# A delta-rule attention layer with its small products in 32- and 64-row tiles of the array

## The chip, the cores and the metric

The kernel runs on the 8 cores of one Trainium2 chip. Each core works on 8 of the 64 sequences, and no core waits for another. The metric is the time on the device, in microseconds (us), of the slowest core.

## What is computed

Three layers follow each other, each added to x: cross attention to a context, a gated delta-rule attention, and a feed-forward layer in quantised numbers. The change touches the second alone. For 16 heads of 128 and 32 tokens a sequence it is, cut short:

```python
q = l2norm(short_conv(h @ Wq, conv_q)) * SCALE      # 4 taps along the tokens, then silu
k = l2norm(short_conv(h @ Wk, conv_k))
v = short_conv(h @ Wv, conv_v)
g = -exp(A_log) * softplus(h @ Wf1 @ Wf2 + dt_bias)  # one decay for each group of 16 of the 128 rows
beta = sigmoid(h @ Wb)
for t in tokens:
    S = S * exp(g[t])
    err = k[t] @ S
    S = S + outer(k[t], beta[t] * (v[t] - err))
    o[t] = q[t] @ S
y = rmsnorm(o * silu(h @ Wg + bg)) * norm_w
x = x + y @ Wo
```

## The kernel before

The loop over tokens is not run. For each sequence and head the products of all keys with all keys and all queries are formed, each of the 8 groups of 16 rows apart, multiplied by the decay between the two tokens, and added up over the groups. That gives two 32 by 32 matrices for each of 128 pairs of sequence and head. A triangular solve turns them into one mixing matrix, and the output is the mixing matrix times the values.

**Blocks and steps.** `delta_attention` works in eight blocks of two heads (K8 = 8, index k) through a loop of steps s. Each engine runs through the same loop and takes block s minus a lag for each kind of work, so the order on each engine is written out by hand. A block of keys and queries passes through:

- `project_qk` (TensorE, line 1180 in `project`): a projection of 8 machine matmuls of 256 columns for queries and one for keys. An f32 matmul of the code is two pairs of weight load and matmul on the engine, so the counts in the rows are twice those of the code.
- `last_taps` (ScalarE, L1366) and `add_taps` (VectorE, L1478): the convolution, the last tap as a copy out of PSUM, the others as six multiply-adds. Then silu (L1392).
- ScalarE makes four masked copies of the keys (L1400, `kx`, by `amask`: group g of each half of the 128 rows) and copies keys and queries to two halves of a zeroed buffer (L1405, `kq2`), and squares the queries (L1408).
- `products` (TensorE, L1201): for each of four quarters q of a block, four matmuls of the code with 128 rows, 128 columns of weights and 128 columns streamed. The result is 128 rows (4 groups by 32 tokens) by 512.
- `spread_decays` (TensorE, L1172 for the first block, L1174 for the others) repeats the decays over the rows, and `scan_decays` (VectorE, L1488) multiplies them up along the tokens.
- `decayed` (VectorE, L1500) multiplies products by decays, `add_halves` (GpSimd, L990) adds the two halves, `sum_halves` (TensorE, L1212, 32 columns of weights, four column tiles) adds over the groups, `gram_out` (ScalarE, L1357) copies the sums out, and SyncE sends them through DRAM to the layout of the solve (L1087, L1080).
- Square sums of the queries (TensorE, L1281): four matmuls of the code a block, with 128 by 128 weights and one column.

**Decays.** They are made once for all blocks, in three bf16 parts. SyncE writes each part to DRAM (L1067) and reads it back in another layout (L1072). There are 9 such reads, three copies of three parts, into 72 rows of `decay`. The weights in `spread` are nonzero in the first 24 of these rows only. Behind the reads SyncE issues the loads of the output, value and gate weights (L1074, L1076).

**Values, gates and solve.** The values go through the same convolution (`value`, `convolve_values`), silu (L1423) and a transpose (L1243), and the gates through a projection and silu (L1431). `solve` on VectorE is a chain of 62 dependent small steps (L1028, L1032) with a few before and three products that give the mixing matrix (L1041). For the values from block 4 on, two solve steps are placed behind each of the six taps; what is left follows at the end. SyncE and ScalarE place the mixing matrices as blocks on the diagonal of `bd` through DRAM (L1093, L1055). TensorE runs 26 bf16 matmuls (L1319) after the second of the three parts of the mixing matrix and before it waits for the placing.

**Outputs.** For each block: mixing times values (TensorE, L1326), a copy out (ScalarE, L1439), the gate (GpSimd, L1140), a square (ScalarE, L1385), square sums (TensorE, L1266), and the output projection (TensorE, L1254), which VectorE scales and adds to x (L1510).

## Time and profile before

| | us |
|---|---|
| median of 3 runs | 397.86 (397.14 to 398.83) |
| the profiled execution | 396.67 |
| its slowest core, first to last instruction | 394.9 |
| the other cores | 388.6 to 394.0 |
| TensorE busy | 338.7 (86%) |
| VectorE busy | 253.3 (64%) |
| ScalarE busy | 209.6 (53%) |
| GpSimd busy | 190.6 (48%) |

The rows of the trace count time from the first instruction of the slowest core. The second layer runs from about 188 to 370 us. A row of a timeline is a run of like instructions of one engine: its start, the time to the end of its last one, engine, line, operation, what it writes and reads, the count, and in brackets how long the engine had been idle before it and who ended that. PE is TensorE's matmuls, PEld its weight loads, DVE is VectorE, ACT ScalarE, POOL GpSimd, SPq and ACTq the queues of SyncE and ScalarE on which DMAs are issued. An engine is only as important as what waits for it in that stretch, so the shares above say little by themselves.

### The profile page before, as it was taken

The page shows a single profiled execution, that of the slowest core. Times are in us where ns is not written, and L with a number is a line of the kernel's source. Part 1 is how long each engine was busy: PE and PEld are TensorE (multiplying, and loading weights), DVE is VectorE, ACT ScalarE, POOL GpSimd, SP SyncE. Part 2 cuts the span into 40 slices and gives each one's busy share as a digit, 9 for nine tenths or more (in the row PEclk, how much of TensorE's full clock was granted, in tenths as well). Part 3 has the DMA queues.
Part 4 walks back from the last instruction along what each step waited for, and adds up shares of the span by engine and source line. Part 5 has one row for each costly group of instructions (what it writes and reads, how often), then busy time and mean ns, then how long its engine had stood idle before and what let it go on. Part 6 is the DMA issues. An engine that isn't in the chain of part 4 may idle for free. (4 is left out here: it accounts for less than half of the span.)

```text
span 394.9 us, 5158 instructions; the slowest of 8 cores (388.6 to 394.9 us)
## 1 busy us (share of the span) xinstructions
PE 338.7 (86%) x1650; PEld 234.2 (59%) x1650; DVE 253.3 (64%) x622; ACT 209.6 (53%) x393; POOL 190.6 (48%) x274
## 2 busy tenths in 40 slices
PE   0899798999999979999883999999996768899655
PEld 0434573545555437658663988888775655699522
DVE  0546117686657795621696699999779993045775
ACT  1356565667696952440489378887372352223042
POOL 6495998788985576130360222244615000346311
PEclk9999999999999998999996699999997889879966
DMA  7999800230000005000029912020220022000000
GB/s 95 305 317 273 254 0 1 78 150 0 2 0 0 4 0 212 0 2 0 3 47 256 366 51 44 11 46 9 52 56 0 4 67 40 2 0 2 1 0 27
DMA packets 22387, 27.42 MB, mean 69 GB/s; under 512 B 10200, under 2 KB 19416, under 8 KB 20696
## 3 DMA queue, kind: packets, MB, share of 16 engines
q1 hardware_dynamic: 21832, 27.02, 24.1%
q8 instruction: 13, 0.21, 0.2%
q10 hardware_dynamic: 528, 0.07, 0.1%
q14 instruction: 14, 0.11, 0.1%
HBM read 25.04 MB, written 2.03 MB: 69 GB/s over the span
## 5 line engine op out<-in xcount | busy, mean ns | idle before, releaser
L434 PE MATMUL xa_wide<-xa_wk,xa_ctxT 128*128 128x512 f32 x128 | 62.6, 617 | 11.4 <-DMA xa_wk<-in_L_xattn_Wk 11.1
L1478 DVE SCALAR_TENSOR_TENSOR da_kq<-da_banks,dw_taps,da_kq 128x248 f32<-128x248 f32 (+1 forms) x144 | 57.2, 458 | 3.5 <-ACT da_kq L1419 2.5
L524 ACT ACTIVATE xa_sq<-xa_wide 128x1024 f32<-128x1024 f32 (+1 forms) x38 | 38.7, 1022 | 30.8 <-PE xa_wide L434 29.3
L990 POOL TENSOR_TENSOR da_pairs<-da_prod 128x256 f32<-128x256 f32 x32 | 22.9, 729 | 53.4 <-DVE da_prod L1500 53.3
L719 POOL TENSOR_TENSOR xa_rk<-xa_rk,top_minus_half 128x16 f32<-128x16 f32 x16 | 47.2, 2953 | 1.3
L1180 PE MATMUL da_banks<-da_xnT,da_wvg 128*128 128x256 f32 x128 | 34.7, 424 | 10.0 <-ACT da_kq L1431 6.6
L569 DVE TENSOR_REDUCE xa_ssk<-xa_sq 128x8 f32<-128x1024 f32 x32 | 38.7, 1213 | 6.7 <-ACT xa_sq L524 6.7
L434 PEld LDWEIGHTS xa_wide<-xa_wk,xa_ctxT 128*128 128x128 f32 x128 | 22.9, 196 | 31.5 <-issue 29.9
L1180 PEld LDWEIGHTS da_banks<-da_xnT,da_wvg 128*128 128x128 f32 x128 | 26.2, 213 | 16.1 <-ACT da_kq L1431 6.4
L1201 PEld LDWEIGHTS da_banks<-da_kq,da_kx 128*128 128x128 f32 x256 | 32.4, 201 | 3.7 <-issue 2.2
L1140 POOL TENSOR_TENSOR da_pairs<-da_pairs,da_kq 128x512 f32<-128x512 f32 x8 | 10.1, 1268 | 49.0 <-ACT da_pairs L1439 49.0
L1201 PE MATMUL da_banks<-da_kq,da_kx 128*128 128x128 f32 x256 | 33.4, 286 | 0.1
L601 DVE CUSTOM_DVE_ANT_0 xa_ssb<-xa_scores,xa_rkb 128x257 f32<-128x257 f32 x32 | 13.6, 425 | 23.3 <-issue 16.9
L1500 DVE TENSOR_TENSOR da_prod<-da_banks,da_E 128x512 f32<-128x512 f32 x32 | 21.3, 684 | 7.1 <-PE da_banks L1201 7.1
L583 DVE COPY xa_rkb<-xa_knorm 128x257 f32<-128x257 f32 x32 | 13.1, 411 | 17.5 <-PE xa_knorm L448 17.5
L1400 ACT ACTIVATE da_kx<-da_kq,dw_amask 128x512 f32<-128x512 f32 x32 | 20.4, 713 | 1.1 <-PE da_banks L1201 0.9
L1488 DVE TENSOR_TENSOR_SCAN da_E<-da_banks,dw_diag 128x512 f32<-128x512 f32 x16 | 19.5, 1218 | 2.3 <-PE da_banks L1174 2.1
L529 ACT ACTIVATE xa_probs<-xa_ssb,xa_mneg 128x257 f32<-128x257 f32 x32 | 16.4, 511 | 6.4 <-DVE xa_mneg L604 6.4
L458 PE MATMUL xa_scores<-xa_ctxT,xa_qp 128*128 128x257 f32 x64 | 19.5, 386 | 0.1
L458 PEld LDWEIGHTS xa_scores<-xa_ctxT,xa_qp 128*128 128x128 f32 x64 | 11.2, 190 | 11.8 <-issue 10.4
L1392 ACT ACTIVATE da_kq<-da_kq 128x512 f32<-128x512 f32 x16 | 9.9, 624 | 14.7 <-DVE da_kq L1478 14.6
L1180 PE MATMUL da_banks<-da_xnT,dw_wq 128*128 128x256 f32 x64 | 17.4, 420 | 0.0
(273 smaller groups left out, 720.5 us busy)
## 6 DMA issues: line engine op xcount, KB each, us to landing
dw_wk<-in_L_xattn_Wq SPq DMA_DIRECT2D x1, 2048.0 KB, 13.0
xa_wo<-in_L_xattn_Wo SPq DMA_DIRECT2D x1, 2048.0 KB, 22.0
dw_wq<-in_L_attn_Wq SPq DMA_DIRECT2D x1, 2048.0 KB, 9.6
dw_wk<-in_L_attn_Wk SPq DMA_DIRECT2D x1, 2048.0 KB, 8.7
da_wo<-in_L_attn_Wo SPq DMA_DIRECT2D x1, 2048.0 KB, 13.2
da_wvg<-in_L_attn_Wv SPq DMA_DIRECT2D x1, 2048.0 KB, 18.6
da_wvg<-in_L_attn_Wg SPq DMA_DIRECT2D x1, 2048.0 KB, 17.1
dw_wk<-in_L_ffn_w_T SPq DMA_DIRECT2D x2, 704.0 KB, 7.0
```

The source lines that it names most:

```text
L434: mm = pe.matmul(out, ctxT[:, use[1], i * P:(i + 1) * P], wk[:, cols], start=True, stop=True)
L458: pe.matmul(scores[:, 0:S], qp[b // GB][:, b % GB, 4 * hg:4 * hg + 4, :].rearrange("c h t -> c (h t)"), ctxT[:, b, :], start=True, stop=Tr ...
L524: act.activation(sq[0:rows, n % 2, :], values, ACT.Square).then_inc(s_sq, 1)
L569: dve.tensor_reduce(dst[:, 8 * half:8 * half + 8], sq[0:rows, n % 2, :].rearrange("p (h d) -> p h d", d=DH), AX.X, ALU.add).then_inc(s_red, 1)
L719: pool.tensor_tensor(rk[:, at, :], rk[:, at, :], minus_half[:, 0:H], ALU.pow).then_inc(s_rk, 1)
L990: pool.tensor_tensor(pairs[:, k % 2, q, :], prod[:, q % 2, 0, :], prod[:, q % 2, 1, :], ALU.add).then_inc(s_half, 1)
L1180: mm = pe.matmul(banks[:, bank, two(h2)], weights[:, c, (2 * k + h2) * DH:(2 * k + h2 + 1) * DH], xnT[:, c, :], start=(c == 0), stop=(c == ...
L1201: mm = pe.matmul(halves[:, :, b, :], kx[:, k % 2, 4 * q + b, :, :].rearrange("p g s -> p (g s)"), kq2[:, k % 2, :, 4 * q + b, :, :].rearra ...
L1400: act.activation(kx[:, k % 2, :, g, :], own_kq[:, :, 0, :], ACT.Copy, scale=amask[:, g:g + 1])
L1478: dve.scalar_tensor_tensor(out=buf[:, bs, d:T], in0=src[:, bs, 0:T - d], scalar=taps[:, row + 3 - d, 2 * k + h2:2 * k + h2 + 1], in1=buf[: ...
L1488: dve.tensor_tensor_scan(E[:, k % 2, 2 * o:2 * o + 2, :, :].rearrange("p q f c -> p (q f c)"), banks[:, ABC, :], diag[:, :, :].rearrange(" ...
L1500: dve.tensor_tensor(prod[:, q % 2, :, :].rearrange("p f (b a t) -> p (f b) a t", a=2, t=T), banks[:, GRAM + q % 2, :].rearrange("p (b a t) ...
```

## The change

Small matmuls are cut to the size of what they need, and the buffers follow.

- **Gram products.** Each matmul of 128 rows by 128 columns of weights and 128 columns streamed becomes four of 32 rows by 64 columns and 64 streamed, each on its own tile of the array (rows 64f + 32g2, output partitions from 64g2). The results of the halves f go to two banks, 3 and 4 for even quarters, 6 and 7 for odd ones. `kx` has two masked copies, by the parity of the group, instead of four. `kq2` and its copies and clears are gone, and `kq` has four slots instead of two.
- **Square sums** (`token_sums`) of queries and outputs take weights of 32 columns, four column tiles, 16 matmuls of the code instead of 4 for a block. Those of the queries move behind the first projection of the step and to a bank of the Gram products.
- **Mixing** is 16 matmuls of 64 rows by 64 columns with 64 streamed for a block, instead of 4 of 128 by 128 with 128; they write two banks.
- **Decays.** One copy of three parts is read (3 DMAs instead of 9). The 72 rows of `decay` are cleared first.
- **Solve.** One solve step instead of two behind each tap.
- Values, gates and outputs use other buffers and banks, and some waits change with them.

```diff
-COPIES = 3
-DECAY_ROWS = COPIES * 3 * NG
+DECAY_ROWS = 9 * NG
...
+        pool.tensor_tensor(self.parity[:, :], self.amask[:, 0:2], self.amask[:, 2:4], ALU.add).then_inc(s_masks, 1)
...
-    kq = m.sb("kq", [P, 2, BB, 2, T])
-    kx = m.sb("kx", [P, 2, BB, HALF, T])
-    kq2 = m.sb("kq2", [P, 2, 2, BB, 2, T])
+    kq = m.sb("kq", [P, SLOTS, BB, 2, T])
+    kx = m.sb("kx", [P, 2, BB, 2, T])
...
+            sp.wait_ge(s_clear, 1)
             for part in range(3):
                 sp.wait_ge(s_adram[part], 16)
-                for copy in range(COPIES):
-                    row = NG * (3 * copy + part)
-                    sp.dma_start(decay[row:row + NG, :, :],
-                                 a_dram[part].rearrange("(h g) n -> g h n", g=NG)).then_inc(s_decay, 16)
+                sp.dma_start(decay[NG * part:NG * part + NG, :, :],
+                             a_dram[part].rearrange("(h g) n -> g h n", g=NG)).then_inc(s_decay, 16)
...
-            for f in range(2):
-                pool.memset(kq2[64 - 64 * f:P - 64 * f, :, f, :, :, :], 0.0).then_inc(s_zero, 1)
-                pool.wait_ge(s_zero, f + 1)
+            pool.memset(decay[:, :, :].rearrange("p h n -> p (h n)").bitcast(F32), 0.0).then_inc(s_clear, 1)
...
+                elif q == 1:
+                    pe.wait_ge(s_tap, TAPS * 4)
                 for b in range(4):
-                    mm = pe.matmul(halves[:, :, b, :], kx[:, k % 2, 4 * q + b, :, :].rearrange("p g s -> p (g s)"),
-                                   kq2[:, k % 2, :, 4 * q + b, :, :].rearrange("p f a t -> p f (a t)"),
-                                   start=True, stop=True)
+                    for g2 in range(2):
+                        for f in range(2):
+                            rows = slice(64 * f + 32 * g2, 64 * f + 32 * g2 + 32)
+                            mm = pe.matmul(banks[64 * g2:64 * g2 + 64, gram_bank(q, f), 2 * T * b:2 * T * b + 2 * T],
+                                           kx[rows, k % 2, 4 * q + b, :, :].rearrange("p g s -> p (g s)"),
+                                           kq[rows, k % SLOTS, 4 * q + b, :, :].rearrange("p a t -> p (a t)"),
+                                           start=True, stop=True)
                 mm.then_inc(s_gram, 1)
+
+            def token_sums(bank, column, squares):
+
+                for t in range(4):
+                    for j in range(4):
+                        first = t * P + 32 * j
+                        mm = pe.matmul(banks[32 * j:32 * j + 32, bank, column + t:column + t + 1],
+                                       squares[:, first:first + 32], one[:, :], start=True, stop=True)
+                return mm
...
                 elif k < 4:
-                    pe.wait_ge(s_prod, 4 * K8 - 3 + k)
+                    pe.wait_ge(s_prod, 4 * K8 - 1)
+                    pe.wait_ge(s_iq, 1)
...
                 for k in now(LAG_GRAM):
+                    pe.wait_ge(s_qsq, k + 1)
+                    pe.wait_ge(s_prod, 4 * k + 1)
+                    token_sums(GRAM, SSQ + 4 * k, qsq[:, k % 2, :]).then_inc(s_ssq, 1)
                     products(k, 2)
                     products(k, 3)
...
                     for t in range(4):
-                        mm = pe.matmul(banks[:, OUT, t * P:(t + 1) * P], v_sb[:, k, t, :], bd[:, 4 * k + t, :],
-                                       start=True, stop=True)
+                        for h in range(2):
+                            for r in range(2):
+                                half = slice(64 * r, 64 * r + 64)
+                                mm = pe.matmul(banks[64 * h:64 * h + 64, OUT + r, 64 * t:64 * t + 64],
+                                               v_sb[half, k, t, 64 * h:64 * h + 64], bd[half, 4 * k + t, half],
+                                               start=True, stop=True)
...
                 act.wait_ge(s_pq, 2 * k + j + 1)
-                if k > 1:
-                    act.wait_ge(s_kx, k - 1)
-                    act.wait_ge(s_qsq, k - 1)
+                if k >= SLOTS:
+                    act.wait_ge(s_gram, 4 * (k - SLOTS + 1))
+                    act.wait_ge(s_kx, k - SLOTS + 1)
+                    act.wait_ge(s_qsq, k - SLOTS + 1)
...
-                    for g in range(HALF):
-                        act.activation(kx[:, k % 2, :, g, :], own_kq[:, :, 0, :], ACT.Copy, scale=amask[:, g:g + 1])
+                    for g in range(2):
+                        ins = act.activation(kx[:, k % 2, :, g, :], own_kq[:, :, 0, :], ACT.Copy, scale=parity[:, g:g + 1])
+                    ins.then_inc(s_kx, 1)
...
                     if k < 4:
-                        act.wait_ge(s_kx, K8 - 1 + k // 2)
-                        act.wait_ge(s_qsq, K8 - 1 + k // 2)
+                        act.wait_ge(s_gram, 4 * (K8 - 1 + k // 2))
...
-                        for _ in range(2):
-                            next(between, None)
+                        next(between, None)
```

## Rows read from the trace of the kernel before

**Rows 1.** Stretches: bounds, length; PE, PEld, DVE, ACT, POOL busy; clock; DMA share; GB/s.

```profile
206.00:214.00 8.00, 1.11 (x8) 0.94 (x9) 5.61 (x13) 7.96 (x14) 0.00 (x0) 0.73 1.02 183
214.00:223.00 9.00, 8.99 (x39) 8.40 (x40) 5.97 (x10) 3.10 (x5) 1.44 (x2) 0.50 1.05 380
242.00:251.50 9.50, 9.50 (x70) 8.21 (x69) 9.27 (x19) 8.00 (x14) 2.88 (x4) 1.00 0.26 57
...
309.30:316.40 7.10, 4.58 (x23) 3.50 (x21) 6.93 (x19) 2.73 (x8) 0.00 (x0) 1.00 0.08 27
...
337.90:349.50 11.60, 10.00 (x49) 8.91 (x49) 1.78 (x5) 3.53 (x6) 5.72 (x5) 0.71 0.01 1
349.50:370.00 20.50, 20.44 (x137) 18.87 (x136) 11.38 (x30) 6.08 (x10) 12.18 (x11) 1.00 0.00 1
```

**Rows 2.** Timeline of all engines, from the decays' reads to the third block.

```profile
202.01 4.38 SPq L1072 DMA_DIRECT2D da_decay<-decay_parts  x9
203.22 2.56 ACT L1400 ACTIVATE da_kx<-da_kq,dw_amask 128x512 f32<-128x512 f32 x4
...
205.69 2.08 ACT L1405 COPY da_kq<-da_kq 64x1024 f32<-64x1024 f32 x2
...
214.01 0.59 PE L1174 MATMUL da_banks<-da_decay,dw_spread 72*128 72x128 bf16 x4 [6.89 <-DMA da_decay<-decay_parts]
...
227.28 2.32 DVE L1478 SCALAR_TENSOR_TENSOR da_kq<-da_banks,dw_taps,da_kq 128x248 f32<-128x248 f32 x6
```

**Rows 3.** Timeline of TensorE, weight loads first, in a settled key and query step.

```profile
239.72 0.14 PEld L1212 LDWEIGHTS da_banks<-da_pairs,dw_diag 128*32 128x32 f32 x4
...
238.78 1.00 PE L1281 MATMUL da_banks<-top_one,da_qsq 128*128 128x1 f32 x8
239.72 1.05 PE L1212 MATMUL da_banks<-da_pairs,dw_diag 128*32 128x512 f32 x4
240.70 1.99 PE L1180 MATMUL da_banks<-da_xnT,dw_wq 128*128 128x256 f32 x8
242.53 1.95 PE L1201 MATMUL da_banks<-da_kq,da_kx 128*128 128x128 f32 x16
244.31 0.39 PE L1174 MATMUL da_banks<-da_decay,dw_spread 72*128 72x128 bf16 x4
244.54 1.95 PE L1180 MATMUL da_banks<-da_xnT,dw_wk 128*128 128x256 f32 x8
```

**Rows 4.** Timeline at the end of the key and query steps.

```profile
277.52 4.06 PE L1201 MATMUL da_banks<-da_kq,da_kx 128*128 128x128 f32 x32
...
288.05 2.34 DVE L1478 SCALAR_TENSOR_TENSOR da_kq<-da_banks,dw_taps,da_kq 128x248 f32<-128x248 f32 x6 [1.99 <-ACT da_kq L1419]
```

**Rows 5.** Timeline of ScalarE and TensorE beside the solve.

```profile
308.73 0.63 ACT L1423 ACTIVATE da_kq<-da_kq 128x512 f32<-128x512 f32 x1 [1.40 <-DVE da_kq L1478]
...
310.71 3.69 PE L1180 MATMUL da_banks<-da_xnT,da_wvg 128*128 128x256 f32 x16 [0.97 <-ACT da_kq L1431]
```

**Rows 6.** Timeline around the solve's end; the last row is of the DMA issues (KB, landing).

```profile
329.16 0.42 DVE L1041 TENSOR_TENSOR da_E<-da_a_bh,da_acc 128x256 f32<-128x256 f32 x1
...
332.33 5.78 PE L1319 MATMUL da_banks<-dw_diag,top_identb 128*128 128x512 bf16 x26
...
332.54 0.51 ACTq L1055 DMA_DIRECT2D da_bd<-mixing  x1
...
337.94 1.05 PE L1326 MATMUL da_banks<-da_bd,da_kx 128*128 128x128 f32 x8
...
da_a_bh<-gram SPq DMA_DIRECT2D x4, 256.0 KB, 3.2
```

**Rows 7.** Timeline of TensorE in a settled output period.

```profile
353.06 1.05 PE L1326 MATMUL da_banks<-da_bd,da_kx 128*128 128x128 f32 x8
...
353.95 0.95 PE L1266 MATMUL da_banks<-top_one,da_prod 128*128 128x1 f32 x8
...
354.77 1.97 PE L1254 MATMUL da_banks<-da_wo,da_pairs 128*128 128x256 f32 x8
```

More of the change, by code:

```diff
@@ L775, in __init__ @@
         self.amask = m.sb("amask", [P, self.HALF])
+        self.parity = m.sb("parity", [P, 2])
         self.spread = m.sb("spread", [DECAY_ROWS, 2, P], BF16)
@@ L876, in delta_attention @@
     TAPS = 6
+    SLOTS = 4
     WARM = 26
@@ L1246, in output @@
             def output(k, q):
-                wait(pe, s_acc, 4 * k + q if k < BESIDE else max(4 * k + q - 3, 4 * BESIDE))
+                wait(pe, s_acc, 4 * k + q - 3)
                 if k == 0 and q == 0:
@@ L1263, in _ @@
                     wait(pe, s_den, k)
-                    for t in range(4):
-                        c = 4 * k + t
-                        mm = pe.matmul(banks[:, GSUM, c:c + 1], zsq[:, k % 2, t * P:(t + 1) * P], one[:, :],
-                                       start=True, stop=True)
-                    mm.then_inc(s_ssz, 1)
+                    token_sums(GSUM, 4 * k, zsq[:, k % 2, :]).then_inc(s_ssz, 1)
                 for k in now(LAG_GRAM):
@@ L1274, in _ @@
                         spread_decays(k, 1)
-                for k in now(LAG_GRAM):
-                    pe.wait_ge(s_qsq, k + 1)
-                    if k == 0:
-                        pe.wait_ge(s_tap, TAPS * 4)
-                    for t in range(4):
-                        c = SSQ + 4 * k + t
-                        mm = pe.matmul(banks[:, YS, c:c + 1], qsq[:, k % 2, t * P:(t + 1) * P], one[:, :],
-                                       start=True, stop=True)
-                    mm.then_inc(s_ssq, 1)
                 for k in sums(s):
```

60 lines of the change are left out of this document (27 added, 33 removed).

## The prediction

> **What bounds the kernel now.** I read the page first, then the busy time by stretches, then the order of the work inside each stretch, and last who waited for whom. The diff touches only the second of the three layers of the kernel, so three stages matter: its start (200 to 232 us), its eight key and query steps (to 288), and the values, the solve and the outputs (to 370).
>
> In a settled key and query step (242 to 251.5) TensorE is busy 9.50 of 9.50 us and VectorE 9.27 [rows 1]: TensorE bounds it, with VectorE 0.23 behind. The order on TensorE [rows 3] gives its sum: Gram products 1.78 for two groups (242.53 to 244.31), so 0.89 a group or 111 ns for each pair of weight load and matmul (an f32 matmul is two such pairs), square sums 0.94, half sums 0.98, a projection 1.83, decays 0.23 (244.31 to 244.54). Four groups, two projections and two decay blocks make 9.6.
>
> At the start it is another matter. From 206 to 214 TensorE works 1.11 us of 8, and from 214 to 223 its granted clock is 0.50, the 1.2 GHz level, while it is busy throughout [rows 1]. It waits 6.89 us for the decays' load [rows 2]. At the end of the solve the mixing matmuls start at 337.94, right behind 26 warming matmuls, although the last solve product ended at 329.58 [rows 6].
>
> **The change part by part**, in us of this execution; minus is a gain.
>
> *Start.* Nine decay DMAs become three. Their issues took 4.38 for nine, 0.49 each [rows 2], and the weights of the next stages queue behind them on SyncE. The first is issued at 202.01; three of them take 1.5, and with a wait for the third part to be written (it is made while the first goes out) the last is issued by about 203.8. A load of this way lands in about 3.2 [rows 6], so it is there by 207, not 214. TensorE is then free of that wait, and VectorE's next: ScalarE drops two of four masked copies (2.56, so 1.28) and both copies to the doubled buffer (2.08) [rows 2], so the first products wait no longer for keys. What is late next is the third block's taps: ScalarE takes them up only after the second block's taps, which don't move, so they gain no more than about 1. Behind them the decay scan, which came after 214.01, can follow at about 212, with no wait between it and two decayed products, a scan and six taps. The taps that began at 227.28 [rows 2] I put at 221 to 223. TensorE still idles for 3 to 4 around 210, so I let the clock stay low for as long as before. Gain 4 to 5.5; I take **-5.0**. The single clear of 72 rows replaces two clears on GpSimd ahead of an idle stretch: nothing. The new wait on SyncE for that clear is over 10 us before it is reached: nothing; the extra parity mask is built at the start of the kernel under other work.
>
> *Key and query steps.* A Gram group goes from 8 pairs of 128 rows and 128 columns to 32 pairs of 32 rows and 64 columns; square sums go from 8 pairs to 32. That makes 160 small pairs a step. What one costs no row shows. In series it would be half of 111 ns, as 64 columns stand for 128: 56 ns. If four tiles run at once it is 14. The nearest rows are the half sums, two 32-column tiles: four passes of 512 columns would take 1.7 in series (a projection's 256 columns take 0.23), and the block took 0.98 and its four weight loads 0.14 [rows 3]. So tiles do run side by side, and loads follow each other closely. I take 16 ns, near the lower end, since those rows are the only ones with tiles. Each change of tile shape costs: the half sums' block exceeds its two passes of 0.43 by 0.12, and I add 0.08 as an estimate for the loads that cannot run ahead across the change. Three more such excursions a step make +0.6. TensorE is then at 2 x 1.83 + 2 x 0.23 + 0.98 + 0.6 + 160 x 0.016 = 8.3, below VectorE's 9.27, which becomes the bound. Its work is unchanged (the decayed product reads two half banks in place of one, the same elements). Gain 0.23 for each of five steps: **-1.2**. The limit for this is 3.6 / 160 = 22 ns a pair. ScalarE loses some 3.4 of its 8 us in a step and isn't late; its waits for buffers in four slots are looser than before.
>
> *End of these steps.* Without projections beside them the last six groups are bound by TensorE: 32 pairs in 4.06, and VectorE later waits 1.99 for the second value block's taps [rows 4]. Six groups and the last square sums shrink from 6.3 to about 3.6, but VectorE's own products and taps (four products and twelve taps) then stand in the way. The second value block, now behind the last decayed product, comes 2 earlier, and the solve's input with it. **-2.0** (-1.0 to -2.5). That ScalarE waits for all Gram products of block 6 before its first value copy costs it 0.3 beside other work; what is queued behind it (a Gram copy out) isn't late.
>
> *Solve.* Solve steps on VectorE stay the same in number and depend on each other; only fewer lie between taps. Between the taps of values 4 to 7 there were two for each tap: the 7.10 from 309.3 are 6.93 of work [rows 1]. With one a tap it is 4.1 to 4.7. But the next value block arrives by a chain that the long taps had hidden: silu, a value copy and a gate copy on ScalarE from 308.73 on, two blocks on TensorE from 310.71 to 314.40 [rows 5], then half of a value's tap copy, together 6.1 to 6.5. VectorE must now wait 1.4 to 2.4 for it in order, and no solve step can pass. With the clock low one block earlier it also waits up to 1.9. I take **+2.5** (+1 to +4).
>
> *Hand-over to the outputs.* The values and gates now end some 6 earlier. Before, the last gate held back both the warming matmuls (from 332.33) and ScalarE's two DMAs of the mixing (332.54), and the mixing matmuls began only as warming ended [rows 6]. Now warming is over before, and the last loads are issued by about 332.1. A load of that way lands in 3.2 [rows 6], so the matmuls start near 335.5 in place of 337.94: **-2.2** (0 to -3). TensorE may idle there for up to 6, so the outputs may begin at the low clock. They did fall to it before (granted 0.71 from 337.9 to 349.5 [rows 1]); I set this at **0** (-0.8 to +2).
>
> *Outputs.* A period is 0.89 for mixing (353.06 to 353.95), 0.82 for square sums, and an output block of a projection's shape, 1.83: 3.5, all TensorE [rows 3, 7], which is busy for 20.44 of 20.5 [rows 1]. Mixing and square sums become 32 small pairs each: 0.5 and 0.5, with two excursions of 0.2. That makes 3.2 a period. GpSimd, the busiest of the others, works for 12.18 of those 20.5, 2.1 in one, so nothing else takes over. Five periods: **-1.5** (-3 to +0.5).
>
> The sum is -5.0 - 1.2 - 2.0 + 2.5 - 2.2 + 0 - 1.5 = -9.4. The profiled execution took 396.67 and would take 387.3; from the median of 397.86 it is **388.5**. The single terms' ends allow 384 to 395 within this case.
>
> **A rule against it.** Gram tiles of rows 0 and 32 write different partitions of one bank at the same time, and in the rows only column tiles share a bank. If two such tiles took turns, 128 of the pairs would cost 28 ns. TensorE would need 5.7 + 3.6 + 0.5 = 9.8 a step, 0.3 more than before in place of 0.23 less. The Trainium skill, TensorEngine Tiling (Array Packing), Restrictions and Gotchas, says this of row tiles and one bank; no row here shows it either way.
>
> **The rivals.**
> 1. *Row tiles take turns at a bank* (just worked out): 5 x 0.5 + 0.5 less gain, **391.5**. Chance 0.10.
> 2. *Small pairs cost more than 22 ns*, because the sequencer hands out two instructions for each and there are four times as many, or because tiles wait for each other. The quickest pairs in the rows are those of the decays, 57 ns [rows 3], but they have 128 columns to stream. It decides from 28 ns: at 30 a step takes 10.5 (+4.8 in five), the outputs 3.9 a period (+2), and the rest cancels: **400**. At 56 a step takes 14.7 (+26), the end of the steps and the outputs add 5 and 12: **437**. Chances 0.10 and 0.12.
> 3. *The clock falls in the steps.* It fell when TensorE did little (206 to 214) and stayed down for 9 us of solid work [rows 1]. The new steps leave TensorE idle a tenth of the time, and its Gram blocks fill half of the array. At 1.2 GHz a step of 8.3 becomes 16. If half of the five steps fall so, that is +17 to +18: **406**. It turns the sign from about a quarter of the stage. Against it: each step keeps 3.7 of full projections, and the output stage held its clock with less. Chance 0.12.
> 4. *The decay wait isn't shortened*, as the third DMA now shares its engines with the big weight loads at once: the start gives 1, not 5: **392.5**. Chance 0.08.
>
> **How the numbers follow.** The forecast has 0.48. Measurement tells about 0.5% (2 us) from no change. Faster by more than that: the forecast, rivals 1 and 4 and nothing else, less 0.04 for their upper ends: 0.62. Within it: rival 2 near 28 to 30 ns and those ends: 0.12. Slower: 0.26. For 8 in 10 the range runs from 384 to 406; outside are rival 2 at its far end and a little on both sides.
>
> **What would show it.** Decays: TensorE's wait for the load below 1 and the taps of 227.28 at 221 to 223. Steps: a period of 9.3, TensorE with idle time, a Gram group of 0.5 to 0.6. Solve: a new wait of VectorE for ScalarE's value copy, 1.5 to 4 in all. Hand-over: warming over before the mixing has landed. Outputs: a period of 3.2. The forecast is wrong if a Gram group takes over 0.8, or if the clock shows 0.50 between 230 and 280.

## The result, and the profile after

The changed kernel takes 383.87 us in the median of 4 runs (381.06 to 389.7) against 398.35 (397.14 to 403.5) for the kernel before, timed with it: a ratio of 0.9622, 95% interval 0.9511 to 0.9732. The forecast was 388.5 in a range of 384 to 406, so the direction was right and the time lies 0.1 below the range. Ratios and intervals leave out runs in which the cores of a die were held at a lower clock, while the medians and ranges printed keep them; on one of the chips used below the kernel before had no other run, and kernels timed there are compared with e1, the changed kernel on that chip.

The profiled execution took 384.27 in place of 396.67, its slowest core 382.5 in place of 394.9. Of the 4.6 between the forecast of 388.5 and the 383.87, 3.0 show in these two executions (-12.4 for the -9.4 forecast); the other 1.6 come from where the two lie among their runs, 1.2 below the 397.86 from which the forecast started and 0.4 above the 383.87.

The second layer can be cut at instructions that both kernels have: the first transposes of the normed x, the first product by decays of blocks 1, 5 and (in its middle) 7, VectorE's first instruction with the norms' epsilon ahead of the solve, its last product for the mixing matrix, the first mixing matmul, the first output projection, and the feed-forward layer's first statistics. Read off the timeline of each core, in us:

| stage | before, slowest core | after, slowest core | before, middle of 8 | after, middle of 8 | forecast |
|---|---|---|---|---|---|
| layer begins at | 188.05 | 189.86 | 186.6 | 186.3 | |
| start, to block 1 | 41.47 | 34.43 | 38.51 | 34.70 | -5.0 |
| four steps, to block 5 | 38.19 | 37.57 | 38.19 | 37.15 | -1.2 (five) |
| from block 5 over block 7 to the solve | 28.21 | 26.42 | 28.20 | 26.98 | -2.0 |
| solve | 33.66 | 36.40 | 33.66 | 36.40 | +2.5 |
| solve's end to mixing | 8.36 | 5.31 | 8.36 | 5.28 | -2.2 |
| mixing to first projection | 8.01 | 6.49 | 8.01 | 6.91 | 0 |
| projections to the next layer | 26.85 | 23.93 | 26.89 | 23.73 | -1.5 |
| rest | 22.14 | 22.13 | 22.13 | 22.13 | 0 |

On the slowest cores the stages give -14.2, of which 1.8 is lost again because that core's layer began later: -12.4, the difference of the two spans. (That core, 6, began the layer at 189.86 and the others at 183.6 to 187.8. It and core 7 were granted a clock of 0.81 for two stretches of 15.2 in the first layer, the others for one of 7.7 to 15.2.) In the middle of the cores the stages give -10.7, near the forecast sum of -9.4. The nearness of the two sums is in part luck: two stages gained less than forecast (by 1.2 and 0.8) and three gained more (by 0.9, 1.1 and 1.7). The way from the solve's end to the mixing is called the hand-over below.

The stretches of the slowest core after (bounds, length; PE, PEld, DVE, ACT, POOL busy; clock; DMA share; GB/s), which answer to [rows 1]:

```profile
212.00:218.00 6.00, 4.75 (x75) 4.06 (x68) 6.00 (x12) 2.38 (x5) 1.41 (x2) 0.51 1.02 275
242.00:251.50 9.50, 8.43 (x194) 6.01 (x194) 9.47 (x19) 4.71 (x11) 2.83 (x4) 1.00 0.01 3
...
330.00:341.00 11.00, 8.59 (x200) 6.86 (x200) 2.26 (x6) 3.42 (x6) 5.73 (x5) 0.53 0.00 1
341.00:360.00 19.00, 18.14 (x388) 14.46 (x376) 13.28 (x34) 6.08 (x10) 12.17 (x11) 1.00 0.01 3
```

VectorE now fills the settled step, 9.47 of 9.50, and TensorE idles for 1.07 of it. From 212 to 218, at a clock of 0.51, it is VectorE too that is busy throughout; in the low stretch of the kernel before it was TensorE. The timeline of the start, the answer to [rows 2]:

```profile
203.82 1.53 SPq L1074 DMA_DIRECT2D da_decay<-decay_parts  x3
...
211.14 0.61 PE L1174 MATMUL da_banks<-da_decay,dw_spread 72*128 72x128 bf16 x4 [2.21 <-DVE da_E L1490]
...
211.67 1.98 PE L1205 MATMUL da_banks<-da_kq,da_kx 32*64 32x64 f32 x64
...
214.76 1.26 DVE L1503 TENSOR_TENSOR da_prod<-da_banks,da_E 128x512 f32<-128x512 f32 x2
...
222.05 2.32 DVE L1481 SCALAR_TENSOR_TENSOR da_kq<-da_banks,dw_taps,da_kq 128x248 f32<-128x248 f32 x6
```

The decays' load is waited for no more; the wait that ends last is for VectorE's scan. 64 Gram pairs take 1.98 at the lower clock. In the kernel before, the 16 large pairs that did this work took 3.73 at that clock:

```profile
214.38 3.73 PE L1201 MATMUL da_banks<-da_kq,da_kx 128*128 128x128 f32 x16
```

At the full clock, in a settled step (TensorE, the answer to [rows 3]):

```profile
245.43 0.43 PE L1216 MATMUL da_banks<-top_one,da_qsq 128*32 128x1 f32 x32
...
245.79 1.16 PE L1205 MATMUL da_banks<-da_kq,da_kx 32*64 32x64 f32 x64
...
246.89 0.40 PE L1174 MATMUL da_banks<-da_decay,dw_spread 72*128 72x128 bf16 x4
...
248.07 1.99 PE L1180 MATMUL da_banks<-da_xnT,dw_wk 128*128 128x256 f32 x8 [0.78 <-DVE da_kq L1481]
```

64 pairs of weight load and matmul in 1.16 are 18 ns a pair, 32 for the square sums in 0.43 are 13 ns. From the solve to the outputs (the answer to [rows 4 to 7]):

```profile
303.42 0.48 DVE L1481 SCALAR_TENSOR_TENSOR da_kx<-da_banks,dw_taps,da_kx 128x248 f32<-128x248 f32 x1 [2.67 <-ACT da_kx L1423]
...
319.35 5.79 PE L1324 MATMUL da_banks<-dw_diag,top_identb 128*128 128x512 bf16 x26 [1.03 <-DVE da_E L1044]
...
324.26 0.42 DVE L1044 TENSOR_TENSOR da_E<-da_a_bh,da_acc 128x256 f32<-128x256 f32 x1
...
326.43 0.91 ACTq L1058 DMA_DIRECT2D da_bd<-mixing  x2
329.99 0.56 PEld L1334 LDWEIGHTS da_banks<-da_bd,da_kq 64*64 64x64 f32 x32 [5.36 <-DMA da_bd<-mixing]
...
331.49 1.13 PE L1334 MATMUL da_banks<-da_bd,da_kq 64*64 64x64 f32 x32 [0.78 <-ACT da_pairs L1441]
...
343.35 0.69 PE L1334 MATMUL da_banks<-da_bd,da_kq 64*64 64x64 f32 x32
343.97 0.43 PE L1216 MATMUL da_banks<-top_one,da_prod 128*32 128x1 f32 x32
...
346.26 0.69 PE L1334 MATMUL da_banks<-da_bd,da_kq 64*64 64x64 f32 x32
```

The one new wait is VectorE's, 2.67, for the last tap of block 7's values. Warming ends at 325.1 and TensorE idles 4.9 until the mixing matrix has landed. A period of the outputs is 2.91 (343.35 to 346.26): 0.62 mixing, 0.36 square sums, 1.93 projection.

### The profile page after: what moved, and what is told of

Its sections match the earlier page's. It is cut to its first block and busy times, and to the rows that moved or that the text cites. A ratio compares the mean times of both kernels' runs of the same rounds, so it can differ in the third digit from the quotient of the medians.

```text
span 382.5 us, 7819 instructions; the slowest of 8 cores (377.5 to 382.5 us)
## 1 busy us (share of the span) xinstructions
PE 321.3 (84%) x2994; PEld 204.8 (54%) x2994; DVE 253.6 (66%) x622; ACT 184.1 (48%) x361; POOL 188.6 (49%) x274
## 5 line engine op out<-in xcount | busy, mean ns | idle before, releaser
L433 PE MATMUL xa_wide<-xa_wk,xa_ctxT 128*128 128x512 f32 x128 | 65.8, 644 | 7.4 <-DMA xa_wk<-in_L_xattn_Wk 7.4
L718 POOL TENSOR_TENSOR xa_rk<-xa_rk,top_minus_half 128x16 f32<-128x16 f32 x16 | 47.1, 2946 | 1.3
L433 PEld LDWEIGHTS xa_wide<-xa_wk,xa_ctxT 128*128 128x128 f32 x128 | 23.8, 204 | 29.3 <-issue 27.5
L1180 PE MATMUL da_banks<-da_xnT,da_wvg 128*128 128x256 f32 x128 | 30.5, 385 | 8.1 <-ACT dw_wq L1433 6.1
L1481 DVE SCALAR_TENSOR_TENSOR da_kq<-da_banks,dw_taps,da_kq 128x248 f32<-128x248 f32 (+2 forms) x96 | 37.0, 455 | 0.3 <-ACT da_kq L1376 0.3
L1140 POOL TENSOR_TENSOR da_pairs<-da_pairs,dw_wq 128x512 f32<-128x512 f32 x8 | 10.1, 1268 | 44.8 <-ACT da_pairs L1441 44.8
L1180 PEld LDWEIGHTS da_banks<-da_xnT,da_wvg 128*128 128x128 f32 x128 | 23.3, 190 | 13.1 <-ACT dw_wq L1433 5.8
L1481 DVE SCALAR_TENSOR_TENSOR da_kx<-da_banks,dw_taps,da_kx 128x248 f32<-128x248 f32 (+2 forms) x48 | 20.2, 459 | 5.2 <-ACT da_kx L1423 5.2
L1205 PE MATMUL da_banks<-da_kq,da_kx 32*64 32x64 f32 x1024 | 20.3, 226 | 3.3 <-DVE da_prod L1503 1.6
L1205 PEld LDWEIGHTS da_banks<-da_kq,da_kx 32*64 32x64 f32 x1024 | 17.7, 138 | 6.2 <-issue 5.7
## 6 DMA issues: line engine op xcount, KB each, us to landing
xa_wo<-in_L_xattn_Wo SPq DMA_DIRECT2D x1, 2048.0 KB, 22.7
```

The source lines that it names most:

```text
L433: mm = pe.matmul(out, ctxT[:, use[1], i * P:(i + 1) * P], wk[:, cols], start=True, stop=True)
L718: pool.tensor_tensor(rk[:, at, :], rk[:, at, :], minus_half[:, 0:H], ALU.pow).then_inc(s_rk, 1)
L1180: mm = pe.matmul(banks[:, bank, two(h2)], weights[:, c, (2 * k + h2) * DH:(2 * k + h2 + 1) * DH], xnT[:, c, :], start=(c == 0), stop=(c == ...
L1205: mm = pe.matmul(banks[64 * g2:64 * g2 + 64, gram_bank(q, f), 2 * T * b:2 * T * b + 2 * T], kx[rows, k % 2, 4 * q + b, :, :].rearrange("p ...
L1481: dve.scalar_tensor_tensor(out=buf[:, bs, d:T], in0=src[:, bs, 0:T - d], scalar=taps[:, row + 3 - d, 2 * k + h2:2 * k + h2 + 1], in1=buf[: ...
```

## The experiments

**The decay reads.** e1 is the changed kernel, e2 the same with the nine reads; e5 is the kernel before and e6 has the three reads alone.

```diff
-                sp.dma_start(decay[NG * part:NG * part + NG, :, :],
-                             a_dram[part].rearrange("(h g) n -> g h n", g=NG)).then_inc(s_decay, 16)
+                for copy in range(3):
+                    row = NG * (3 * copy + part)
+                    sp.dma_start(decay[row:row + NG, :, :],
+                                 a_dram[part].rearrange("(h g) n -> g h n", g=NG)).then_inc(s_decay, 16)
...
-                        pe.wait_ge(s_decay, 16 * 3)
+                        pe.wait_ge(s_decay, 16 * 9)
```

> The changed kernel beside the others, on the same chip and in the same rounds, as the base for what is put back or taken out of it. It should give 381 to 385 us and a ratio to the kernel before near 0.962. From the start of the second layer (the first transposes of the normed x) to the first decayed product of block 1 the slowest core should take 35 to 36 us, the eight cores within about 1.5 us of each other.

> The changed kernel with the three copies of each decay part read back, 9 DMAs as before. Theory: the fewer reads are what shortened the start and drew the cores together, so the first decayed product of block 1 comes 3 to 4 us later in the middle of the cores and 5 to 7 later on the slowest, TensorE waits again for the decays' load beyond 212 us, and the kernel takes 387 to 390 us. Rival: the start was shortened by the copies that ScalarE dropped (3.4 us of it), and the loads land when they land; then the start stays within 1 us of the changed kernel's and the time with it.

e1 took 387.72 us (386.71 to 388.37), above the 381 to 385 expected: in each of its runs two to six cores had a mean clock of 0.88. e2 took 387.38 (385.57 to 387.95): the same. The start is 35.03 in the middle of the cores in e1 (34.7 to 35.7) and 35.12 in e2. So the rival holds, as far as the reads go: put back, they cost nothing. In e2 (timeline of core 1, whose layer began at 184.78) TensorE does wait for them, and it makes no difference:

```profile
206.91 0.58 PE L1176 MATMUL da_banks<-da_decay,dw_spread 72*128 72x128 bf16 x4 [2.87 <-DMA da_decay<-decay_parts]
...
209.69 1.26 DVE L1505 TENSOR_TENSOR da_prod<-da_banks,da_E 128x512 f32<-128x512 f32 x2
```

The first product by decays comes 24.9 after the layer's beginning, as in the changed kernel (214.76 less 189.86), and on the slowest of e2's cores 25.7. Whether the start needed ScalarE's dropped copies, the other half of the rival, no run tests: none puts them back.

> The kernel before, for its own trace beside the kernels that change one part of it. Cores whose clock record shows no level but 1.0 and 0.50 in the second layer should repeat its start: the decays' load seen by TensorE 22.7 to 26.0 us after the layer's first transposes, the first decayed product at 25.6 to 28.5, the fifth (first of block 1) at 36.5 to 41.5.

> The kernel before with this part alone: three decay reads into rows cleared first, nothing else. The changed kernel with nine reads kept its start (fifth decayed product 35.1 us after the layer's first transposes, as with three), so the reads were not needed for the gain once the products were small. Theory now: both parts can bring it, the reads only part of it. With the load in time the first decayed product comes at 24.9 as in the changed kernel (0.7 to 3.6 earlier), on all cores alike, but the large products at the low clock stand between it and the third one (5.7 to 9.1 us later in the kernel before, 4.8 to 5.9 in the changed one); the fifth comes at 36 to 38, 1 to 3 us earlier than before in the middle of the cores. Rival: the load is all of it: the fifth comes at 34.5 to 35.5 as in the changed kernel. Second rival: the large products set the pace alone, and the fifth stays at 38 to 39.

e5 took 395.83 us (ratio to the kernel before 1.0057, 1.001 to 1.0103, though it is that kernel: what this comparison can be off by), e6 395.41 (1.0014, 0.997 to 1.0058). By the two ratios the reads alone are worth 0.4%, less than these intervals are wide, so no gain is shown in the time. The traces do show one in the start: in the middle of the cores it goes from 37.85 to 35.80, and on the slowest from 41.7 to 39.5. The theory had the size, 1 to 3 in the middle. But the spread over the cores stays: on three of the eight the start is 38.2 to 39.5, on those whose clock stays low for 10.24 or 13.65, and on the other five, where it is low for 3.41, 35.8. e6 also has a cost of its own (timeline of core 1; VectorE's instruction of this line takes 0.29 in e5):

```profile
188.29 3.82 POOL L1102 MEMSET da_kq<- 64x2048 f32 x2
...
190.97 1.29 DVE L1459 TENSOR_SCALAR da_acc<-da_f 128x256 f32<-128x256 f32 x1 [1.38 <-ACT da_f L1343]
```

The clears of `kq2`, pushed back by the clear of the decays' rows, end at 192.11 and VectorE's instruction, begun at 190.97, at 192.26. The Trainium skill, SBUF — State Buffer, section "SBUF: two separate sides", says that some VectorE instructions and GpSimd's take a shared port in turns, each for a whole instruction; the two ends 0.15 apart agree. This makes what follows 1.0 later: TensorE's first spread of decays comes 22.3 behind the layer's beginning, and 21.3 in the changed kernel. Without it the start of the five cores would be some 34.8, an estimate from these numbers, which is the changed kernel's. In the middle of the cores the reads alone can therefore bring all that the start gained, and the small products together with ScalarE's dropped copies can too (e2); only on the cores whose clock stays low for long do the reads not suffice.

**Doubled Gram matmuls.** Each Gram matmul of the changed kernel is issued twice.

```diff
-                            mm = pe.matmul(banks[64 * g2:64 * g2 + 64, gram_bank(q, f), 2 * T * b:2 * T * b + 2 * T],
...
+                            for _ in range(2):
+                                mm = pe.matmul(banks[64 * g2:64 * g2 + 64, gram_bank(q, f), 2 * T * b:2 * T * b + 2 * T],
...
```

> The changed kernel with every Gram matmul issued twice (same operands, same result), to put a cost back that is near the one removed: a block of 64 pairs becomes 128, 2.3 us for 1.16 at the full clock and 4.0 for 2.0 at the lower one; the kernel before had 1.78 and 3.6. Theory: the small products are why the start shrank beyond what the decays' load gave, so the third decayed product, 4.8 to 5.9 us behind the first in the changed kernel, goes back to 6.5 to 8 on most cores, and the fifth from 35.0 to 37 to 39. In the steps TensorE's sum goes from some 7.9 to 10.2 us, so the period goes from 9.25 to 10.2 (+4 in four steps), which also gives the price of a pair by its slope: 0.018 x 128 = 2.3. Rival: the start is paced by VectorE and ScalarE, and the fifth stays at 35 to 36.

404.63 us, 17 more than e1. The start goes from 35.0 to 38.2 in the middle of the cores, where the kernel before has it, and spreads again, from 36.8 to 40.0, though the first product by decays comes as early as in e1. The third is 5.3 to 7.9 behind the first; the theory had 6.5 to 8 on most cores, and three are there. On cores 4 and 5, whose clock record has no level but 1.0 and 0.50 in the second layer, four steps take 41.8 in place of 37.0, 10.45 each (10.2 expected). In a step of core 4:

```profile
245.89 2.24 PE L1206 MATMUL da_banks<-da_kq,da_kx 32*64 32x64 f32 x128
```

128 pairs in 2.24 against 64 in 1.16: a further pair costs 17 ns. So the start depends on what the Gram products cost. The dose is larger than what was removed, 2.24 at the full clock for the 1.78 of the kernel before, so the 38.2 doesn't say how much of the gain is theirs.

**The order of the tiles.**

```diff
-                for b in range(4):
-                    for g2 in range(2):
-                        for f in range(2):
+                for g2 in range(2):
+                    for f in range(2):
+                        for b in range(4):
```

> The changed kernel with the Gram matmuls of a quarter in another order: all eight pairs (four sequences) of one tile follow each other before the next tile's. Theory: a tile is 32 by 64 and its matmul streams 64 columns, so pairs that alternate between four tiles run side by side (18 ns a pair in 1.16 us for 64), while pairs on the same tile must wait for each other, 27 to 30 ns at the least for the columns alone. A block of 64 pairs then takes 1.8 to 3.5 us in place of 1.16, TensorE paces the steps again and their period goes from 9.25 to 9.6 or up to 11: 3 to 10 us more in the kernel. Rival: loads and streams of following pairs overlap as well on one tile, or the engine is held by what it must issue and not by the tiles; then nothing changes, 1.16 and 9.25.

428.28 us (425.01 to 429.06), 41 more than e1 and slower than the kernel before on that chip (411.48). Part of the 41 is the clock: six cores of the trace were granted 0.81 at best, and took 415 to 424; the two others took 399.3 and 400.6, about 20 more than such cores of e1 (378.2 to 381.9). TensorE of core 0 at full clock:

```profile
237.78 2.69 PE L1205 MATMUL da_banks<-da_kq,da_kx 32*64 32x64 f32 x64
```

42 ns a pair in place of 18, with the same 64 pairs. TensorE then paces the steps, and four of them take 45.9 and 47.1 on the two cores and 55.6 to 58.0 on the six, with stretches of 0.50 between those of 0.81. The block is in the theory's range (1.8 to 3.5), while the period of 11.5 or more and the time lie above what it had. Next to each other, pairs on one tile wait for each other, and what makes the small products cheap is the order that goes round the four tiles.

**One or two solve steps.** e4 puts two behind each tap of the changed kernel, e7 one in the kernel before.

```diff
-                        next(between, None)
+                        for _ in range(2):
+                            next(between, None)
```

> The changed kernel with two solve steps behind each tap of the values from block 4 on, as before. Theory: the solve itself goes back from 36.4 us to 33.7 (-2.7), because the steps fill VectorE's wait for the next values, and the values and gates end some 6 us later, so that warming and the last loads again follow the last gate and the way from the solve's end to the mixing matmuls goes from 5.3 us back to 7 to 8.4 (+2 to +3): the sum is -1 to +0.5, the same time within the measurement. Rival: the earlier values are not what shortened the hand-over (the smaller Gram work ahead of them is enough, as it moves everything on TensorE forward); then the hand-over stays at 5.3 and the kernel is 2.5 us faster than the changed one.

387.27 and 388.87 us beside 387.72 for e1; in two more runs, of 406.55 and 408.24, two cores had a mean clock of 0.81. On the four cores of the trace with no level but 1.0 and 0.50 in the second layer the solve takes 33.6 (34.1 on one) in place of 36.4 and the hand-over 8.1 to 8.5 in place of 5.3: -2.8 and +2.9. The theory holds: by itself, one solve step for two shows no gain in this kernel.

> The kernel before with this part alone: one solve step behind each tap of the values from block 4 on. Theory: the solve grows from 33.7 us to 36.4 or more (+2.7), because VectorE now waits about 2.7 in one place for the next values' last tap, which the long taps had hidden; the way from the solve's end to the mixing matmuls shrinks from 8.4 us by some 3, as the values and gates end earlier by 6. The sum is within 0.5 of nothing. Rival: the large Gram products ahead hold TensorE back so that the values come no earlier; the solve grows by 4 or more and the hand-over gives only 1 to 2 back: 2 to 3 us slower.

398.74 us, ratio 1.0128 (1.0068 to 1.0189), 0.7% above e5. The solve takes 37.0 (+3.4) and the hand-over 6.0 (-2.1), between the theory and its rival, and a third term came in that neither had: from the mixing to the first projection 9.95 in place of 8.0. TensorE idles 5.6 ahead of the mixing, and then (stretches of core 6, then the timeline of core 5 at such a clock):

```profile
338.00:349.00 11.00, 11.00 (x48) 10.23 (x48) 2.42 (x7) 2.43 (x4) 4.96 (x5) 0.56 0.01 1
```

```profile
338.11 2.08 PE L1326 MATMUL da_banks<-da_bd,da_kx 128*128 128x128 f32 x8 [5.63 <-DMA da_bd<-mixing]
...
342.92 1.87 PE L1266 MATMUL da_banks<-top_one,da_prod 128*128 128x1 f32 x8
```

The clock is at 0.50, the 1.2 GHz level, for 17.07 on all eight cores; in the kernel before it was for 6.83. The rival's 2 to 3 us are there, by another way than it had. The changed kernel idles as long (4.9) and has it low for 10.24 or 13.65, but there a mixing block costs 1.13 and square sums 0.60 at that level, not 2.08 and 1.87. So the fewer solve steps need the small products: they bring idle time ahead of the outputs, and small products make the low clock that follows cheap. The small products don't need the fewer steps (e4).

**Square sums as before.** Weights of 128 columns in the changed kernel, for queries and outputs.

```diff
-                    for j in range(4):
-                        first = t * P + 32 * j
-                        mm = pe.matmul(banks[32 * j:32 * j + 32, bank, column + t:column + t + 1],
-                                       squares[:, first:first + 32], one[:, :], start=True, stop=True)
+                    mm = pe.matmul(banks[:, bank, column + t:column + t + 1],
+                                   squares[:, t * P:(t + 1) * P], one[:, :], start=True, stop=True)
```

> The changed kernel with the square sums of queries and outputs as before: weights of 128 columns, 8 pairs of weight load and matmul in place of 32 small ones. Theory: in the key and query steps VectorE is the bound by then and TensorE has 0.6 to 0.8 us to spare, so the 0.5 (0.94 against 0.43) costs almost nothing there, under 0.1 a step; in the outputs TensorE is the bound and a period goes from 2.91 to 3.35 or 3.4, so that stage grows by 3 (7 or 8 blocks of 0.45 less what lies outside it), and the kernel takes 2 to 3 us more. Rival: TensorE still paces the steps, whose period then goes from 9.25 to 9.7: 2 us more in the four steps, 4 to 5 in all.

393.54 us, ratio 0.999 (0.9948 to 1.0032), and 0.6% below e5: nearly all that the change gained is gone, where 2 to 3 us were expected. Four steps take 36.98, as in the changed kernel: hidden, by theory. An output period at the full clock is 3.44 in place of 2.91, for the 3.35 or 3.4 expected. But the outputs take 30.5 in place of 23.7 in the middle of the cores, and 1.5 more pass before them. In the worst core (core 7) the stretches read

```profile
337.00:355.00 18.00, 18.00 (x143) 14.35 (x142) 5.43 (x14) 3.65 (x6) 6.42 (x6) 0.50 0.01 2
357.00:367.00 10.00, 10.00 (x115) 8.36 (x115) 6.07 (x16) 2.43 (x4) 5.47 (x5) 1.00 0.00 0
```

TensorE is busy in all of the 18 us and stays at 0.50. Its low stretch is 30.72 there, 20.48 on core 0 and 13.65 on core 4. Of the 6.8, some 3 are the longer periods (0.53 for each of five or six) and the rest is the clock: with 5.1 of low clock behind the first projection the outputs take 26.9 (core 4), with 22.5 of it 35.15 (core 7), 0.47 for each us. Why it comes back later here than in the changed kernel isn't settled.

**Filling the new wait.** Two solve steps only behind the taps of value block 6, on two chips.

```diff
-                        next(between, None)
+                        for _ in range(2 if k == 6 else 1):
+                            next(between, None)
```

> The changed kernel with two solve steps in place of one behind the six taps of value block 6 alone. Theory: VectorE waits 2.67 us there for the last tap of block 7's values, and six more dependent steps of some 0.4 us fit into it, so they come off what is left at the end: the solve goes from 36.4 us to 34.3 (-2.1), the values and gates end no later, the hand-over grows by no more than 0.5, and the kernel gains 1.5 to 2 us on the changed one. Rival: the hand-over waits for something that doesn't move (the last values, the gates), and what the solve gives up comes back as a longer hand-over: 0.

> Two solve steps behind the taps of value block 6 alone. On one chip it was 384.4 beside 387.7 us for the changed kernel measured in another call. Theory: the solve is 2.4 us shorter (33.9 to 34.6 for 36.4) and nothing gives it back, so it is 2 to 2.5 us faster than the changed kernel beside it. Rival: the 3.3 us between the two calls were the chip's state, and the difference beside it is under 1 us.

384.38 us beside e1's 387.72; on the second chip 382.52 beside e13, the changed kernel there (times of both below). The solve takes 33.9 in place of 36.4 and the hand-over stays at 5.3: the wait can be filled, and that gains 2. Something is given back all the same. Everything behind the solve comes 2.5 earlier, the clock does not always follow, and on three cores of e14 9.0 to 9.4 of low clock lie behind the first projection, for 3.1 to 5.2 on seven cores of e13: the outputs of these three take 26.1 to 26.3, not 23.3 to 23.9.

**Keeping TensorE busy ahead of the outputs.**

```diff
-    WARM = 26
+    WARM = 46
...
+                    if k < 3:
+                        pe.wait_ge(s_v, K8)
+                        for _ in range(3):
+                            pe.matmul(banks[:, ABC, :], identb[:, :],
+                                      diag[:, 0:BB // 2, :].rearrange("p b t -> p (b t)").bitcast(BF16), start=True, stop=True)
```

> The changed kernel with 46 warming matmuls for 26 and three more behind each of the first three mixing blocks, so that TensorE hardly idles between the solve's end and the first output projection. In the changed kernel its granted clock is 0.50 for 10.24 or 13.65 us from about the start of the mixing, and with full square sums for up to 30.72. Theory: the idle 4.9 us between warming and mixing make it fall; kept busy it stays at 1.0, the mixing to the first projection goes from 6.9 us to about 5.5, and the outputs from 23.7 to 20.5 or 21: 3 to 5 us less. Rival: the clock falls all the same, as other low stretches in this kernel (3.41 us each) came in busy steps too; then the extra matmuls cost 0 to 1 us.

388.41 us, 0.7 more than e1, where 3 to 5 less were expected. All eight cores of its trace were granted 0.81 there, so the 46 matmuls took 12.2 or more and held up the mixing (9.05 behind the solve in place of 5.3). In the outputs the clock fell to 0.50 on one core only, for 3.41, and they took 24.4, for 25.8 and 27.7 on the two cores of e1 at 0.81. Hence a shorter one (38) on another chip, beside the changed kernel, and both edits together (32):

> The changed kernel again, as the base for the three beside it on the same chip: 381 to 388 us by the chip; on cores with no level but 1.0 and 0.50 the clock stands at 0.50 for 6.83 to 13.65 us around the first output blocks, the outputs (first projection to the feed-forward layer) take 23.3 to 24, the hand-over 5.3, the solve 36.4.

> The changed kernel with 38 warming matmuls for 26 and three behind each of the first three mixing blocks. Theory: TensorE's idle 4.9 us ahead of the mixing and the gaps in its first blocks are what lets the clock fall; with them filled it stays at 1.0 through the outputs, these take 20.4 to 21 us for 23.7, and the kernel is 2.5 to 3.5 us faster than the changed one. Then about as much of the outputs' time in the changed kernel is still the clock, and of the 4.3 that the outputs gained over the kernel before, 0.6 for each of seven blocks is the shorter work and the rest is what the low clock no longer doubles. Rival: the fillers only move the low stretch to a later place, or delay the mixing by as much: within 1 us.

> Both: two solve steps behind the taps of value block 6, 32 warming matmuls and three behind each of the first three mixing blocks. If both theories hold they add up, as one works before the mixing and one behind it: 4.5 to 6 us faster than the changed kernel beside it. If the clock falls all the same, only the 2 to 2.5 of the solve.

| | median us of all runs | ratio to before, interval | low clock at the outputs | mixing to projection | outputs |
|---|---|---|---|---|---|
| e13, the changed kernel | 388.54 | 0.9818 (0.970 to 0.9935) | 10.24 to 17.07 | 6.92 | 23.80 |
| e14, two at six | 382.52 | 0.9742 (0.9639 to 0.9846) | 6.83 to 13.65 | 6.48 | 23.69 |
| e15, 38 warming | 383.11 | 0.9735 (0.966 to 0.9809) | 0 to 10.24 | 6.40 | 21.91 |
| e16, both | 382.84 | 0.9633 (0.9565 to 0.9701) | 0 to 3.41, two cores at 0.81 | 6.40 | 21.91 |

Runs in which no core's mean clock was under 0.92: e13 384.2 and 384.5; e14 381.95 to 383.6; e15 382.2 to 383.1; e16 378.9, 379.1 and 380.5. So the first gains 2, the second 1.4 (2.5 to 3.5 expected), and together they gain 5 on the changed kernel, as expected, and beat both. That is more than the sum of the two; e16 has 32 warming matmuls and not 38, and no run tells the warming from the three matmuls behind each mixing block. In e15 core 7's clock stayed up (its stretches):

```profile
327.50:334.00 6.50, 5.34 (x171) 3.23 (x165) 0.32 (x2) 2.79 (x5) 3.77 (x4) 1.00 0.01 3
334.00:344.00 10.00, 10.00 (x224) 8.09 (x222) 6.75 (x18) 3.65 (x6) 7.67 (x7) 1.00 0.02 4
```

and its outputs took 21.9. The low clock therefore still costs the outputs of the changed kernel 1.9. In the kernel before, the clock of core 4 in e5 stayed at 1.0 too, and its outputs took 25.06, against 26.95 in the middle of the cores: again 1.9. By this one core the clock took as much before as after, and the outputs' gain is the shorter work: 25.06 less 21.91 is 3.15, and 3.16 was measured.

## Why the prediction was right or wrong

The kernel got faster, as forecast, and by more: two steps of the prediction failed, the start and the outputs, and on the slowest core both gave more than it had. That the time lies only 0.1 outside the range is within what the runs differ by.

**Key and query steps and solve: right in mechanism and size.** In the steps TensorE falls behind VectorE and idles, with a period of 9.25 to 9.4 by core for the 9.27 forecast, a Gram group of 0.58 and 18 ns a pair for the 16 taken. Four steps gain 1.0 in the middle of the cores and 0.6 on the slowest (0.23 each forecast). The solve grows by 2.74 (forecast +2.5) through one wait of 2.67 for ScalarE (1.4 to 2.4 forecast).

**The rivals.** Row tiles don't take turns at a bank. 28 ns a pair were worked out for that, with a pair at 56; with the 42 of e9 for a pair on its own tile it would be 21, an estimate, and 18 were measured, so the margin is small. The Trainium skill, TensorEngine Tiling (Array Packing), Restrictions and Gotchas, has different row tiles unable to use one bank at the same time. Here tiles of rows 0 and 32 write other partitions of one bank and no turn taking shows at 18 ns; the measurement decides. Rival 2 (pairs that wait for each other, 437 at 56 ns) isn't this kernel but is e9: 42 ns and 428. Rival 3, the clock in the steps, came in a small form. The forecast called itself wrong if the clock showed 0.50 between 230 and 280, and on cores 1, 2, 5 and 7 it did, for 3.41 from 265.3 to 267.4 on. There the stage to the solve takes 27.5 to 27.7 in place of 26.3 to 26.5, about 1.3 more; the slowest core had no such stretch. Rival 4 fell (TensorE doesn't wait for the load), and e2 shows that it would have cost nothing.

**Start: forecast -5.0, measured -7.0 on the slowest core and -3.8 in the middle.** The step that failed is the cause. The forecast gave the gain to the decays' load, with ScalarE's dropped copies to follow it, and had no term for the small products; and it let the clock stay low for as long as before. The clock was low for 6.83 on the slowest core, not 13.65, and the taps put at 221 to 223 came at 222.05 in a layer that had begun 1.8 later. With nine reads the gain stays (e2). With three alone the middle gains 2.0, but the cores with a long low clock stay at 38.2 to 39.5 (e6). Small products cost 1.98 at the low clock where the large ones cost 3.73, and the start is short and nearly the same on all cores: 34.4 to 35.6, where it was 36.5 to 41.5. e12, which doubles the products, opens the spread again. What ScalarE's dropped copies add is not shown. The time is that of the slowest core, and the forecast, made on one core, had no term for a spread that closes.

**End of the steps: forecast -2.0, measured -1.2** in the middle and -1.8 on the slowest core, less than forecast and within its bounds.

**Hand-over: forecast -2.2, measured -3.1.** The order was as forecast, warming over first and the landing last. The forecast had the last of the mixing's loads issued about 2.5 and the mixing matmuls 5.9 behind the solve's last product, and took 2.2 of the 2.4 that this gives; they came about 2.4 and 5.3 behind it: the term was sized 0.9 too small.

**Outputs: forecast 0 and -1.5, measured -1.1 (mixing to first projection) and -3.2, mis-sized.** This is the other step that failed. The excursions to another tile shape were put at 0.2 each on top of 0.5 for 32 pairs. Measured are 0.62 and 0.36 for the blocks with all that: 2.91 a period, not 3.2, and 5 x 0.3 is 1.5 of the missing 1.7. At the start of the outputs the clock does fall, and for longer than before (10.24 or 13.65 for 6.83), as feared, but the forecast held the first blocks at their old length. At 0.50 mixing and square sums of a block cost 1.13 and 0.60 in place of 2.08 and 1.87 (e7).

## What to carry to other kernels

Small matmuls are worth as much as their order: round the tiles 18 ns a pair, one tile after the other 42. A wait seen on one core should be looked for on the others too, since closing a spread between cores gains more than the middle of them shows. Where the clock is low, shorter work saves more: two Gram groups went from 3.73 to 1.98 there, and from 1.78 to 1.16 at the full clock. An edit that ends work earlier ahead of a transfer makes idle time on TensorE, so what follows should be priced at the lower clock, or the gap filled.

## What the runs showed of the hardware that was not expected

- 64 f32 pairs on four tiles take 1.16 us (18 ns), 32 pairs with one streamed column 0.43 (13 ns); 64 pairs in runs of eight on the same tile take 2.69 (e9).
- With TensorE busy in every microsecond, the granted clock stayed at 0.50 for 18 us (e8, core 7), where the changed kernel has 10.24 or 13.65 of it; with more warming and 3 bf16 matmuls behind each of the first mixing blocks it was 0 to 10.24 (e15) and 0 to 3.41 (e16, six cores).
- A VectorE instruction of 0.29 took 1.29 beside a GpSimd clear and ended 0.15 behind it (e6).
- With nine decay reads TensorE started on the decays 22.7 to 26.3 behind the layer's beginning in the kernel before (its two traces) and 21.3 to 24.0 in the changed one (e2); why isn't settled.
